# A fused attention and feed-forward layer on eight cores: the fold loaded whole ahead of x, and rstd put onto products instead of x

## The chip, the cores and the metric

The kernel runs on one Trainium2 chip, on 8 cores at once, all with the same program and each with its own data. The time is the device time of the slowest core, in microseconds (us). Engines are named as the profile names them: PE (TensorE, matmuls; PEld its weight loads), DVE (VectorE), ACT (ScalarE), POOL (GpSimd), SP (SyncE, which here issues nearly all DMAs).

## What is computed

```python
xn = (x - mean(x)) / sqrt(var(x) + 1e-5)           # x: 2 batches, 2048 tokens, 512 wide; no gain, no offset
qf, kf = xn @ Wq.T, xn @ Wk.T                       # rank 64; all 16 heads share the scores
attn = softmax(qf @ kf.T)                           # over the 2048 tokens of the batch
s = (attn @ (xn @ Wv.T)) @ Wo.T
ffn = (silu(xn @ w_gate.T) * (xn @ w_up.T)) @ w_down.T     # 2048 hidden
out = x + s * silu(ffn)
```

All heads have the same weights, so s = attn @ xn @ VO with VO = Wv.T @ Wo.T, a 512x512 matrix. The kernel makes it first (the **fold**).

## The kernel before

Each core owns 512 tokens: four tiles of 128 tokens by 512. It attends over the 2048 tokens of its batch: its own four tiles and twelve others. Products of TensorE take float32 values as a pair: a rounded copy (`_hi`, type fp32r) and the rest (`_lo` = whole - hi). A product is then three matmuls, hi by hi, hi by lo and lo by hi (`SPLIT`); a helper `triple` issues them (L347). ScalarE makes nearly all rounded copies (`copy`, L568), VectorE the rests (`rest`, L707).

**The start.** SP's queue loads, in this order: the fold's weights (`fold_whole`, from `wvo`; four blocks j of Wv and Wo; block 0 in halves, blocks 1 and 2 whole), the four own tiles of x (`xn_whole`), the last fold block in three pieces, the gate and up weights of chunk 0, and so on. TensorE multiplies fold block 0 (`fold_first`) and blocks 1 and 2 (`fold_part`, L380, three groups of four matmuls each) as split pairs, and the last block as plain float32 (`fold_whole_part`, L354, two matmul records for each of four products). Meanwhile VectorE takes the statistics of the own tiles (`BN_STATS`, printed as BATCH_NORM_STATS2, L728, and the aggregate L876), makes rstd = 1/sqrt(var + eps) from ScalarE's square root (L747 to L750) and normalizes each tile (L756: minus mean, times rstd). TensorE transposes the four tiles (`turn`, L387, sixteen matmuls), three fold products before them and one after. ScalarE and VectorE split the transposed x into `xt_own`; `first_gate` (L442) is the first product with it and starts the loop.

**The loop.** The 2048 hidden columns are 16 chunks c. Of each, TensorE computes gate (`gate`, L347), up (`up`, L475) and, one chunk late, the down product of c-1. ScalarE takes the silu of the gate from PSUM (L672), VectorE multiplies by the up product (L918, `gated_whole`), and both split that for the down product. SP loads the gate and up weights of a chunk (`gu_whole`) when an up product has freed their buffer; ScalarE rounds them to `gu_hi`, VectorE makes `gu_lo`. Everything else of the layer is laid beside these steps by a table: `put(stage, indices, places...)` hangs a stage's steps on (chunk, GATE, UP, DOWN or REST), and each engine goes through the stages of a place in the order of the table. So queries and keys (L407), scores (L426), the row maxima (`find_max`), the exponentials (from chunk `EXP_AT`) and the split of the other tiles (`split_xn`) run inside the loop. The other twelve tiles get their rstd from a guess on VectorE and three Newton steps on GpSimd (L332 to L335), which has no other work after it has made the identity matrix (L316) and constants.

**The end.** After chunk 15 comes the attention product (L521), p by xn for 16 tiles, the product with VO, the division by the sums (L945, times silu of the feed-forward result) and the residual.

## Time and profile before

| | us |
|---|---|
| median of 3 runs | 227.76 (227.70 to 228.62) |
| the profiled execution | 228.1 |
| its span on the slowest core (core 2) | 226.6 |
| its span on the other seven | 225.2 to 226.1 |
| PE, DVE, ACT, POOL busy on core 2 | 220.1, 159.4, 113.9, 4.3 |

The span runs from the first to the last instruction of a core; the execution's own time is 1.5 us longer. The profile page describes core 2. The granted clock is that of TensorE as the chip's throttle allowed it, 1.00 for 2.4 GHz and 0.50 for 1.2 GHz.

### The profile page before, as it was taken

The page shows a single profiled execution, that of the slowest core. Times are in us where ns is not written, and L with a number is a line of the kernel's source. Part 1 is how long each engine was busy: PE and PEld are TensorE (multiplying, and loading weights), DVE is VectorE, ACT ScalarE, POOL GpSimd, SP SyncE. Part 2 cuts the span into 40 slices and gives each one's busy share as a digit, 9 for nine tenths or more (in the row PEclk, how much of TensorE's full clock was granted, in tenths as well). Part 3 has the DMA queues.
Part 4 walks back from the last instruction along what each step waited for, and adds up shares of the span by engine and source line. Part 5 has one row for each costly group of instructions (what it writes and reads, how often), then busy time and mean ns, then how long its engine had stood idle before and what let it go on. Part 6 is the DMA issues. An engine that isn't in the chain of part 4 may idle for free.

```text
span 226.6 us, 3437 instructions; the slowest of 8 cores (225.2 to 226.6 us)
## 1 busy us (share of the span) xinstructions
PE 220.1 (97%) x986; PEld 181.9 (80%) x986; DVE 159.4 (70%) x297; ACT 113.9 (50%) x199; POOL 4.3 (2%) x20
## 2 busy tenths in 40 slices
PE   7699999999999999999999999999999999999994
PEld 7576888888888888888888888888888888888883
DVE  2485997986995957588986674988620899962255
ACT  4205887554664556563344288474316999302200
POOL 1000000000005000000000000000000000000000
PEclk9969999999999999999999999999999999999999
DMA  6999987795214030504404412422103900000013
GB/s 145 257 311 306 344 234 307 197 250 204 77 64 137 5 139 1 142 0 140 136 15 130 139 33 108 142 85 57 46 0 97 276 0 1 0 3 0 0 46 139
DMA packets 10193, 26.69 MB, mean 118 GB/s; under 512 B 960, under 2 KB 1984, under 8 KB 9536
## 3 DMA queue, kind: packets, MB, share of 16 engines
q1 hardware_dynamic: 9744, 25.17, 35.7%
q10 hardware_dynamic: 432, 1.31, 1.8%
q8 instruction: 8, 0.13, 0.2%
q14 instruction: 9, 0.07, 0.1%
HBM read 24.38 MB, written 2.10 MB: 117 GB/s over the span
## 4 chain that ended last, share of the span: by engine, by line
PE 94%; DMA 3%; DVE 0%; SPq 0%; ACT 0%; issue 0%; DVEq 0%; ACTq 0%
PE ps L347 43%; PE ps L475 19%; PE ps L521 19%; PE ps L380 3%; PE ps L426 3%; DMA fold_whole<-wvo 3%; PE ps L407 2%; PE ps L354 2%; PE ps L442 1%; PE ps L387 1%; SPq L276 0%; ACT fold_hi L568 0%; DVE g L945 0%; DVE x_res L948 0%; PE ps L395 0%
## 5 line engine op out<-in xcount | busy, mean ns | idle before, releaser
L475 PE MATMUL ps<-xt_own,gu_hi 128*128 128x512 f32 x128 | 39.5, 390 | 0.0
L347 PE MATMUL ps<-xt_own,gu_hi 128*128 128x512 f32 x120 | 36.9, 389 | 0.0
L707 DVE TENSOR_TENSOR gu_lo<-gu_whole,gu_hi 128x512 fp32r<-128x512 f32 x32 | 21.9, 687 | 13.1 <-ACT gu_hi L568 13.1
L475 PEld LDWEIGHTS ps<-xt_own,gu_hi 128*128 128x128 f32 x128 | 23.9, 188 | 5.0 <-issue 0.2
L568 ACT ACTIVATE gu_hi<-gu_whole 128x512 fp32r<-128x512 f32 x32 | 19.1, 624 | 14.9 <-DMA gu_whole<-wgu 14.9
L347 PEld LDWEIGHTS ps<-xt_own,gu_hi 128*128 128x128 f32 x120 | 22.5, 188 | 4.7
L475 PE MATMUL ps<-xt_own,gu_lo 128*128 128x512 f32 x64 | 24.9, 389 | 0.0
L347 PE MATMUL ps<-down_hi,gated_hi 128*128 128x512 f32 x64 | 24.9, 389 | 0.0
L347 PE MATMUL ps<-down_lo,gated_hi 128*128 128x512 f32 x64 | 24.9, 389 | 0.0
L347 PE MATMUL ps<-down_hi,gated_lo 128*128 128x512 f32 x64 | 24.9, 389 | 0.0
L521 PE MATMUL ps<-p_hi,xn_hi 128*128 128x512 f32 x64 | 24.9, 389 | 0.0
L521 PE MATMUL ps<-p_lo,xn_hi 128*128 128x512 f32 x64 | 24.9, 389 | 0.0
L521 PE MATMUL ps<-p_hi,xn_lo 128*128 128x512 f32 x64 | 24.9, 389 | 0.0
L347 PE MATMUL ps<-xt_own,gu_lo 128*128 128x512 f32 x60 | 23.4, 389 | 0.0
L568 ACT ACTIVATE gated_hi<-gated_whole 128x512 fp32r<-128x512 f32 x16 | 10.1, 631 | 17.2 <-DVE gated_whole L918 15.5
L860 DVE TENSOR_TENSOR p_sum<-p_sum,p_whole 128x512 f32<-128x512 f32 x15 | 10.3, 685 | 9.9 <-ACT p_whole L622 9.9
L672 ACT ACTIVATE silu<-ps 128x512 f32<-128x512 f32 x16 | 9.6, 598 | 10.1 <-PE ps L347 9.9
L475 PEld LDWEIGHTS ps<-xt_own,gu_lo 128*128 128x128 f32 x64 | 12.0, 188 | 2.5
L347 PEld LDWEIGHTS ps<-down_lo,gated_hi 128*128 128x128 f32 x64 | 12.0, 188 | 2.5
L521 PEld LDWEIGHTS ps<-p_lo,xn_hi 128*128 128x128 f32 x64 | 12.0, 188 | 2.5
L347 PEld LDWEIGHTS ps<-down_hi,gated_lo 128*128 128x128 f32 x64 | 12.0, 188 | 2.5
L521 PEld LDWEIGHTS ps<-p_hi,xn_lo 128*128 128x128 f32 x64 | 12.0, 188 | 2.5
(127 smaller groups left out, 375.4 us busy)
## 6 DMA issues: line engine op xcount, KB each, us to landing
gu_whole<-wgu SPq DMA_DIRECT2D x16, 512.0 KB, 4.9
down_whole<-wdown SPq DMA_DIRECT2D x16, 256.0 KB, 3.3
xn_whole<-x SPq DMA_DIRECT2D x3, 1024.0 KB, 11.2
xr_whole<-xt SPq DMA_DIRECT2D x2, 1024.0 KB, 17.4
fold_whole<-wvo SPq DMA_DIRECT2D x2, 512.0 KB, 7.5
xn_whole<-x SPq DMA_DIRECT2D x4, 256.0 KB, 9.2
fold_scratch<-fold_out SPq DMA_DIRECT2D x1, 1024.0 KB, 6.2
xr_whole<-xt ACTq DMA_DIRECT2D x1, 1024.0 KB, 8.1
```

The source lines that it names most:

```text
L347: ins = mm(dst, stat(a), mov(b), start=(first and i == 0), stop=(last and i == 2))
L354: mm(ps[:, k, :], fold_whole[:, KD - 1, WV, k * P:(k + 1) * P], fold_whole[:, KD - 1, WO, :], start=False, stop=True).then_inc(fold_done, 1)
L380: mm(ps[:, k, :], fold[a][:, j, WV, k * P:(k + 1) * P], fold[b][:, j, WO, :], start=False, stop=False)
L387: one = nc.tensor.transpose(ps[:, TURN_BANKS[k], t * P:(t + 1) * P], xn_whole[:, t, k * P:(k + 1) * P], ident[:])
L407: last = mm(ps[:, B_SIDE, :], wkk[:, k, :], (xr_hi, xr_lo)[b][n % 2][:, k, :], start=(k == 0 and b == HI), stop=(k == KD - 1 and b == LO))
L426: last = mm(ps[:, B_SIDE + j % 2, :], keys[:, j * P:(j + 1) * P], qs[:, h, :], start=(h == HI), stop=(h == LO))
L475: last = mm(ps[:, B_UP, :], (gu_hi, gu_lo)[a][c % 2][:, 1, k, :], xt_own[:, b, k, :], start=(k == 0 and i == 0), stop=(k == KD - 1 and i = ...
L521: last = mm(ps[:, B_AX + k, :], xn[a][:, j, k * P:(k + 1) * P], p[b][:, j, :], start=(j == 0 and i == 0), stop=(j == TILES - 1 and i == 2))
L568: return nc.scalar.activation(dst, src, ACT.Copy)
L672: nc.scalar.activation(silu[:, c % 2, :], ps[:, GATE_BANK[c], :], ACT.Silu).then_inc(silu_done, 1)
L707: return nc.vector.tensor_tensor(dst, whole, first.bitcast(F32), ALU.subtract)
L860: nc.vector.tensor_tensor(p_sum[:], p_sum[:], p_whole[:, j, :], ALU.add).then_inc(summed, 1)
```

## The change

- **Own x only centred.** The four own tiles get minus mean, no longer times rstd, before they are transposed: GpSimd does tiles 0 to 2 (`centre`, L336 of the changed kernel), VectorE tile 3 (L805).
- **rstd as a row.** GpSimd improves rstd of the own tokens by one Newton step (`own_deviation`) and copies its 4 columns into place (`lay_out_rstd`, seven copies); VectorE transposes them to `rstd_row`, with the 512 own tokens along the row (`spread_rstd`). VectorE multiplies each gate product by it (`scale_gate`, L822), ScalarE's silu reads that result from SBUF instead of PSUM. The up product stays unscaled: rstd of a token is then a factor of the whole feed-forward result, and the last silu takes it as its scale. The queries get `rstd_row`, the scores of key tile j and the split exponentials p_hi and p_lo get rstd of tile j as ScalarE's scale or VectorE's third operand.
- **Other tiles.** They are no longer normalized ahead (the stage `norm` goes): the hi copy subtracts the mean (`neg_mean` as bias), the lo rest too.
- **The fold.** All four blocks are split; the last one is loaded whole, ahead of x. Twelve matmuls (`fold_split`) take the place of the float32 ones, nine before the transposes and three after. ScalarE rounds both parts of the last block.
- **Loads and banks.** The gate and up weights of chunk 0 come as two loads; the up product of chunk 0 has a PSUM bank of its own; a gate product waits for the scaling of the one before instead of the silu.
- **Order.** The table of `put` is new; in the chunks of `HIGH_FIRST` and `LOW_FIRST` the next gate weights are split ahead of the other work of the chunk.

```diff
+CENTRED_BY_POOL = 3
+HIGH_FIRST = (9, 11, 12, 13, 14,)
+LOW_FIRST = (9, 11, 13, 14,)
...
-put("shift", range(TILES), (8, UP), (9, GATE), (9, UP), (10, GATE), (11, GATE), (12, GATE), (13, GATE), (14, GATE))
-EXP_AT = 11
...
+put("scores", range(TILES), (6, UP), (6, DOWN), (7, GATE), (7, UP), (7, DOWN), (8, GATE), (8, UP), (8, DOWN))
+put("find_max", [0], (8, REST))
+put("shift", range(TILES), (9, UP), (9, REST), (10, UP), (10, DOWN), (11, UP), (12, UP), (13, UP), (14, UP))
+EXP_AT = 12
...
-put("split_xn", range(XN_BESIDE), *[(c, GATE) for c in range(8, HC)])
+put("split_xn", range(XN_BESIDE), (7, GATE), (8, GATE), (9, REST), (10, GATE), (10, DOWN), (11, GATE), (12, REST), (14, DOWN))
...
-            for j in range(1, KD - 1):
+            for j in range(1, KD):
                 load_wvo(j)
             for t in range(TT):
                 sp.dma_start(xn_whole[:, t, :], x[t]).then_inc(x_loaded[t], 16)
-            sp.dma_start(fold_whole[:, KD - 1, WO], wvo[KD - 1, :, WO]).then_inc(wvo_loaded[KD - 1], 16)
-            for i, half in enumerate(HALVES):
-                sp.dma_start(fold_whole[:, KD - 1, WV, half], wvo[KD - 1, :, WV, half]).then_inc(wv_last_loaded[i], 16)
-            load_gu(0)
+            for part in (GATE, UP):
+                sp.dma_start(gu_whole[0][:, part], wgu[0, :, part]).then_inc(gu_first_loaded[part], 16)
...
+            def centre(t):
+                pool.wait_ge(aggr_ready, t + 1)
+                nc.gpsimd.tensor_tensor(xn_whole[:, t, :], xn_whole[:, t, :], mv[:, t, 0:1].broadcast_to([P, DIM]),
+                                        ALU.subtract).then_inc(centred_pool, 1)
+            def own_deviation():
+                v, w, r = mv[:, 0:TT, 1], newton[:, 0:TT], rstd[:, 0:TT]
+                link(nc.gpsimd.tensor_scalar(var[:, 0:TT], v, EPS, None, ALU.add))
+                pool.wait_ge(own_guess, 1)
+                link(nc.gpsimd.tensor_tensor(w, r, r, ALU.mult))
+                link(nc.gpsimd.tensor_tensor(w, w, var[:, 0:TT], ALU.mult))
+                link(nc.gpsimd.tensor_scalar(w, w, -0.5, 1.5, ALU.mult, ALU.add))
+                nc.gpsimd.tensor_tensor(r, r, w, ALU.mult).then_inc(own_rstd, 1)
+            def lay_out_rstd():
+                pool.wait_ge(own_rstd, 1)
+                by_quad = own_cols[0:QUAD, :].rearrange("p (t q) -> p q t", q=QUADS)
+                for q in range(QUADS):
+                    nc.gpsimd.tensor_copy(by_quad[:, q, :], rstd[q * QUAD:(q + 1) * QUAD, 0:TT]).then_inc(own_cols_ready, 1)
+                pool.wait_ge(own_cols_ready, QUADS)
+                for q in range(1, QUADS):
+                    nc.gpsimd.tensor_copy(own_cols[q * QUAD:(q + 1) * QUAD, :], own_cols[0:QUAD, :]).then_inc(own_cols_ready, 1)
...
+            for t in range(CENTRED_BY_POOL):
+                centre(t)
+            pool.wait_ge(aggr_ready, TT)
+            own_deviation()
+            lay_out_rstd()
...
-            def fold_whole_part(k):
-                pe.wait_ge(wvo_loaded[KD - 1], 16)
-                pe.wait_ge(wv_last_loaded[k // 2], 16)
...
-            def fold_part(j, i):
+            def fold_split(j, i, blocks):
                     pe.wait_ge(wo_hi_ready, j + 2)
-                    pe.wait_ge(wv_hi_ready, j + 2)
-                else:
-                    pe.wait_ge(wvo_lo, 2 * j + 2 + i)
-                for k in range(KD):
-                    mm(ps[:, k, :], fold[a][:, j, WV, k * P:(k + 1) * P], fold[b][:, j, WO, :],
-                       start=False, stop=False)
+                    if j < KD - 1:
+                        pe.wait_ge(wv_hi_ready, j + 2)
+                    else:
+                        pe.wait_ge(last_wv_hi, 1)
+                elif a == LO:
+                    pe.wait_ge(wv_lo, j)
+                else:
+                    pe.wait_ge(wo_lo, j)
+                for k in blocks:
...
             def turn(t):
-                pe.wait_ge(xn_ready, t + 1)
+                if t < CENTRED_BY_POOL:
+                    pe.wait_ge(centred_pool, t + 1)
+                else:
+                    pe.wait_ge(centred_dve, t - CENTRED_BY_POOL + 1)
...
-                wait(pe, silu_done, c)
+                if GATE_BANK[c - 1] == B_GATE:
+                    pe.wait_ge(gate_scaled, c)
...
-                wait(pe, mul_done, c)
+                if c == 0:
+                    pe.wait_ge(fold_copied, 2)
+                elif UP_BANK[c - 1] == B_UP:
+                    pe.wait_ge(mul_done, c)
...
-                    fold_part(j, i)
-            for k in range(KD - 1):
-                fold_whole_part(k)
+                    fold_split(j, i, range(KD))
+            for i in range(3):
+                fold_split(KD - 1, i, range(KD - 1))
             for t in range(TT):
                 turn(t)
-            fold_whole_part(KD - 1)
+            for i in range(3):
+                fold_split(KD - 1, i, [KD - 1])
...
-                copy(p_hi[:, j, :], p_whole[:, j, :]).then_inc(p_hi_ready, 1)
+                nc.scalar.activation(p_hi[:, j, :], p_whole[:, j, :], ACT.Copy, scale=rstd[:, j:j + 1]
...
+                if j < TT:
+                    copy(xn_hi[:, j, :], xn_whole[:, j, :]).then_inc(xn_hi_ready, 1)
+                else:
+                    act.wait_ge(neg_mean_ready, 1)
+                    nc.scalar.activation(xn_hi[:, j, :], xn_whole[:, j, :], ACT.Identity, bias=neg_mean[:, j:j + 1]
+                                         ).then_inc(xn_hi_ready, 1)
...
-            for j in range(1, KD - 1):
+            for j in range(1, KD):
                 act.wait_ge(wvo_loaded[j], 16)
+                if j == KD - 1:
+                    copy(fold_hi[:, j, WV], fold_whole[:, j, WV]).then_inc(last_wv_hi, 1)
                 copy(fold_hi[:, j, WO], fold_whole[:, j, WO]).then_inc(wo_hi_ready, 1)
+            for k in range(2):
+                store_fold(k)
             act.wait_ge(aggr_ready, TT)
             nc.scalar.activation(std[:], mv[:, 0:TT, 1], ACT.Sqrt, bias=eps_col[:, 0:1]).then_inc(std_ready, 1)
-            store_fold(0)
             split_gu(0, GATE)
-            split_gu(0, UP)
             for k in range(KD):
                 turn(k)
+            split_gu(0, UP)
             act.wait_ge(wqk_loaded, 16)
             copy(wqk_hi[:], wqk_whole[:]).then_inc(wqk_hi_ready, 1)
...
             for c in range(HC):
+                if c in HIGH_FIRST:
+                    split_gu(c + 1, GATE)
                 beside(stages, (c, GATE))
-                act.wait_ge(gate_done, c + 1)
-                wait(act, mul_done, c - 1)
-                nc.scalar.activation(silu[:, c % 2, :], ps[:, GATE_BANK[c], :], ACT.Silu).then_inc(silu_done, 1)
-                if 0 < c < HC - 1:
+                act.wait_ge(gate_scaled, c + 1)
+                nc.scalar.activation(silu[:, c % 2, :], silu[:, c % 2, :], ACT.Silu).then_inc(silu_done, 1)
+                if 0 < c < HC - 1 and c not in HIGH_FIRST:
                     split_gu(c + 1, GATE)
...
+                nc.scalar.activation(g[:, t, :], ps[:, t, :], ACT.Silu, scale=rstd[:, t:t + 1]).then_inc(g_ready, 1)
...
+            def centre(t):
+                dve.wait_ge(aggr_ready, t + 1)
+                nc.vector.tensor_scalar(xn_whole[:, t, :], xn_whole[:, t, :], mv[:, t, 0:1], None, ALU.subtract
+                                        ).then_inc(centred_dve, 1)
...
-            def normalize(t):
-                if t >= TT:
-                    dve.wait_ge(newton_done, NEWTON_STEPS)
-                nc.vector.tensor_scalar(xn_whole[:, t, :], xn_whole[:, t, :], mv[:, t, 0:1], rstd[:, t:t + 1],
-                                        ALU.subtract, ALU.mult).then_inc(xn_ready, 1)
+                nc.vector.reciprocal(rstd[:, 0:TT], std[:]).then_inc(own_guess, 1)
+            def spread_rstd():
+                dve.wait_ge(own_cols_ready, 2 * QUADS - 1)
+                nc.vector.transpose(rstd_row[:].rearrange("p (b i) -> p b i", i=QUAD),
+                                    own_cols[:].unsqueeze(2).broadcast_to([P, QUADS * TT, QUAD])).then_inc(rstd_row_ready, 1)
+            def scale_gate(c):
+                dve.wait_ge(gate_done, c + 1)
+                dve.wait_ge(rstd_row_ready, 1)
+                wait(dve, mul_done, c - 1)
+                nc.vector.tensor_tensor(silu[:, c % 2, :], ps[:, GATE_BANK[c], :], rstd_row[:], ALU.mult
+                                        ).then_inc(gate_scaled, 1)
...
+                nc.vector.scalar_tensor_tensor(p_lo[:, j, :], p_whole[:, j, :], rstd[:, j:j + 1],
+                                               p_hi[:, j, :].bitcast(F32), ALU.mult, ALU.subtract).then_inc(p_lo_ready, 1)
...
+                    dve.wait_ge(last_wv_hi, 1)
+                rest(fold_lo[:, j, WV], fold_whole[:, j, WV], fold_hi[:, j, WV]).then_inc(wv_lo, 1)
+                dve.wait_ge(wo_hi_ready, j + 2)
+                rest(fold_lo[:, j, WO], fold_whole[:, j, WO], fold_hi[:, j, WO]).then_inc(wo_lo, 1)
+            for t in range(TT):
                 statistics(t)
-                aggregate(t - 1)
-            aggregate(TT - 1)
-            own_deviation()
-            for t in range(TT):
-                normalize(t)
+                aggregate(t)
+                if t >= CENTRED_BY_POOL:
+                    centre(t)
+            guess_own()
...
+            spread_rstd()
             split_gu(1, GATE)
-            split_gu(1, UP)
             for c in range(HC):
+                if c in LOW_FIRST:
+                    split_gu(c + 1, GATE)
                 beside(stages, (c, GATE))
-                if 0 < c < HC - 1:
+                scale_gate(c)
+                if c == 0:
+                    split_gu(1, UP)
+                elif c < HC - 1 and c not in LOW_FIRST:
                     split_gu(c + 1, GATE)
                 beside(stages, (c, UP))
                 dve.wait_ge(up_done, c + 1)
```

VectorE at the start, before: the rests of fold block 2, then statistics (BN_STATS) and aggregates (BN_AGGR), rstd, and the normalization of the own tiles.

```order
L707 TENSOR_TENSOR fold_lo<-fold_whole,fold_hi 128x512 x2
L728 BN_STATS stats<-xn_whole 128x6 x2
L876 BN_AGGR mv<-stats 128x2
L728 BN_STATS stats<-xn_whole 128x6
L876 BN_AGGR mv<-stats 128x2
L728 BN_STATS stats<-xn_whole 128x6
L876 BN_AGGR mv<-stats 128x2 x2
L747 RECIPROCAL rstd<-std 128x4
L748 SCALAR_TENSOR_TENSOR newton<-rstd 128x4
L749 SCALAR_TENSOR_TENSOR newton<-mv,newton 128x4
L750 SCALAR_TENSOR_TENSOR rstd<-newton,rstd 128x4
L756 TENSOR_SCALAR xn_whole<-xn_whole,mv,rstd 128x512 x4
```

The same place in the changed kernel:

```order
L766 TENSOR_TENSOR fold_lo<-fold_whole,fold_hi 128x512 x4
L787 BN_STATS stats<-xn_whole 128x6
L955 BN_AGGR mv<-stats 128x2
L787 BN_STATS stats<-xn_whole 128x6
L955 BN_AGGR mv<-stats 128x2
L787 BN_STATS stats<-xn_whole 128x6
L955 BN_AGGR mv<-stats 128x2
L787 BN_STATS stats<-xn_whole 128x6
L955 BN_AGGR mv<-stats 128x2
L805 TENSOR_SCALAR xn_whole<-xn_whole,mv 128x512
L810 RECIPROCAL rstd<-std 128x4
L766 TENSOR_TENSOR gu_lo<-gu_whole,gu_hi 128x512
```

Two rests more stand ahead of the statistics, each tile is aggregated at once, and three of four centrings, as well as the steps from the reciprocal to rstd, are gone from here.

GpSimd in the changed kernel, from the identity matrix to the Newton steps of the other tiles; before, `L332 TENSOR_TENSOR newton<-rstd 128x12` followed the first row directly.

```order
L323 AFFINE_SELECT ident<-ident 128x128
L336 TENSOR_TENSOR xn_whole<-xn_whole,mv 128x512 x3
L342 TENSOR_SCALAR var<-mv 128x4
L344 TENSOR_TENSOR newton<-rstd 128x4
L345 TENSOR_TENSOR newton<-newton,var 128x4
L346 TENSOR_SCALAR newton<-newton 128x4
L347 TENSOR_TENSOR rstd<-rstd,newton 128x4
L354 COPY own_cols<-rstd 32x4 x4
L357 COPY own_cols<-own_cols 32x16 x3
L364 TENSOR_TENSOR newton<-rstd 128x12
```

Centring, the Newton step of the own rstd and its laying out now stand there, and the other tiles' Newton steps are queued behind them.

VectorE in chunks 14 and 15, before; the two rows L918 are the products of chunk 14 and of chunk 15:

```order
L707 TENSOR_TENSOR xn_lo<-xn_whole,xn_hi 128x512
L707 TENSOR_TENSOR gu_lo<-gu_whole,gu_hi 128x512
L756 TENSOR_SCALAR xn_whole<-xn_whole,mv,rstd 128x512
L918 TENSOR_TENSOR gated_whole<-ps,silu 128x512
L707 TENSOR_TENSOR gu_lo<-gu_whole,gu_hi 128x512
L707 TENSOR_TENSOR down_lo<-down_whole,down_hi 128x512
L756 TENSOR_SCALAR xn_whole<-xn_whole,mv,rstd 128x512
L707 TENSOR_TENSOR gated_lo<-gated_whole,gated_hi 128x512
L756 TENSOR_SCALAR xn_whole<-xn_whole,mv,rstd 128x512
L707 TENSOR_TENSOR xn_lo<-xn_whole,xn_hi 128x512
L918 TENSOR_TENSOR gated_whole<-ps,silu 128x512
```

The changed kernel from the scaling of gate 14 to that of gate 15; just ahead of the first row stands `L766 TENSOR_TENSOR gu_lo<-gu_whole,gu_hi`, the low half of the gate weights of chunk 15:

```order
L822 TENSOR_TENSOR silu<-ps,rstd_row 128x512
L923 TENSOR_TENSOR p_whole<-p_whole,max_row 128x512 x2
L1001 TENSOR_TENSOR gated_whole<-ps,silu 128x512
L766 TENSOR_TENSOR gu_lo<-gu_whole,gu_hi 128x512
L766 TENSOR_TENSOR down_lo<-down_whole,down_hi 128x512
L944 SCALAR_TENSOR_TENSOR xn_lo<-xn_whole,mv,xn_hi 128x512
L766 TENSOR_TENSOR gated_lo<-gated_whole,gated_hi 128x512
L933 TENSOR_TENSOR p_sum<-p_sum,p_whole 128x512
L935 SCALAR_TENSOR_TENSOR p_lo<-p_whole,rstd,p_hi 128x512
L933 TENSOR_TENSOR p_sum<-p_sum,p_whole 128x512
L935 SCALAR_TENSOR_TENSOR p_lo<-p_whole,rstd,p_hi 128x512
L822 TENSOR_TENSOR silu<-ps,rstd_row 128x512
```

The scalings (L822) are new, three normalizations (L756) are gone, and sums and rests of the exponentials (L933, L935) stand ahead of the scaling of gate 15.

## Rows read from the trace of the kernel before

**Rows 1.** page, part 1: busy us, share of the span, instructions; core 2

```profile
PE 220.1 (97%) x986; PEld 181.9 (80%) x986; DVE 159.4 (70%) x297; ACT 113.9 (50%) x199; POOL 4.3 (2%) x20
```

**Rows 2.** stretches, core 2: stretch, us, busy (x), granted clock, DMA share, GB/s

```profile
12.20:14.00 1.80, 1.80 (x6) 1.34 (x5) 1.80 (x5) 0.00 (x0) 0.00 (x0) 0.50 1.03 294
22.40:223.40 201.00, 200.95 (x899) 166.50 (x897) 146.57 (x266) 107.21 (x188) 3.44 (x12) 1.00 0.32 103
```

**Rows 3.** chain that ended last, core 2: start, us, what

```profile
9.93 7.32 PE ps L380 x24
17.25 2.58 PE ps L354 x6
19.82 1.75 PE ps L387 x16
...
22.43 2.78 PE ps L442 x12
```

**Rows 4.** spans and mean granted clocks of the cores

```profile
core 0: 225.5 us, clock 0.998
...
core 2: 226.6 us, clock 0.992
...
core 7: 226.1 us, clock 1.000
```

**Rows 5.** timeline, core 7, PE: start, us, line, out<-in, [idle before]

```profile
9.94 1.17 PE L380 MATMUL ps<-fold_hi 128*128 128x512 f32 x4 [1.89 <-ACT fold_hi L568]
...
16.49 2.81 PE L354 MATMUL ps<-fold_whole 128*128 128x512 f32 x6 [0.85 <-DMA fold_whole<-wvo]
...
21.56 0.58 PE L442 MATMUL ps<-xt_own,gu_hi 128*128 128x512 f32 x1
```

**Rows 6.** chain that ended last, core 7

```profile
6.51 9.84 DMA fold_whole<-wvo
...
21.91 2.76 PE ps L442 x12
```

**Rows 7.** timeline, core 2, DVE at the start

```profile
12.54 1.28 DVE L728 BATCH_NORM_STATS2 stats<-xn_whole 128x6 f32<-128x512 f32 x2
13.73 0.16 DVE L876 BATCH_NORM_AGGREGATE mv<-stats 128x2 f32<-128x6 f32 x1
...
17.13 1.92 DVE L756 TENSOR_SCALAR xn_whole<-xn_whole,mv,rstd 128x512 f32<-128x512 f32 x4
```

**Rows 8.** timeline, core 2, weights of chunk 15 and its gate product

```profile
155.63 1.16 ACT L568 ACTIVATE gu_hi<-gu_whole 128x512 fp32r<-128x512 f32 x2 [2.40 <-DMA gu_whole<-wgu]
...
156.37 0.69 DVE L707 TENSOR_TENSOR gu_lo<-gu_whole,gu_hi 128x512 fp32r<-128x512 f32 x1 [0.62 <-ACT gu_hi L568]
...
157.75 0.61 PE L347 MATMUL ps<-xt_own,gu_hi 128*128 128x512 f32 x2
```

**Rows 9.** timeline, core 2, POOL and DVE beside it

```profile
1.64 0.29 POOL L316 TENSOR_SCALAR_AFFINE_SELECT ident<-ident 128x128 f32<-128x128 f32 x1 [0.20 <-POOL ident L314]
...
68.80 0.68 DVE L707 TENSOR_TENSOR gu_lo<-gu_whole,gu_hi 128x512 fp32r<-128x512 f32 x1
...
69.09 0.46 POOL L335 TENSOR_TENSOR rstd<-rstd,newton 128x12 f32<-128x12 f32 x1
...
69.41 0.70 DVE L707 TENSOR_TENSOR down_lo<-down_whole,down_hi 128x512 fp32r<-128x512 f32 x1
...
71.03 0.21 POOL L335 TENSOR_TENSOR rstd<-rstd,newton 128x12 f32<-128x12 f32 x1
```

**Rows 10.** groups by form, DVE, core 2: busy us, mean ns, idle before

```profile
L945 DVE SCALAR_TENSOR_TENSOR g<-ps,rinv,g 128x512 f32<-128x512 f32 x3 | 2.2, 749 | 3.8 <-PE ps L347 3.8
```

**Rows 11.** timeline, core 0, first gate, and around gate 12

```profile
20.88 0.58 PE L442 MATMUL ps<-xt_own,gu_hi 128*128 128x512 f32 x1
...
129.96 1.15 ACT L568 ACTIVATE gu_hi<-gu_whole 128x512 fp32r<-128x512 f32 x2 [2.42 <-DMA gu_whole<-wgu]
...
132.07 0.62 PE L347 MATMUL ps<-xt_own,gu_hi 128*128 128x512 f32 x2
```

152 lines of the change are left out of this document (82 added, 70 removed).

## The prediction

> **What bounds the kernel now.** I read the busy shares first: TensorE is busy for 97% of the span [rows 1]. A busy share can hide waits between matmuls, so I take the stretches next: from 22.4 to 223.4 us TensorE is busy 200.95 of 201 us at the full granted clock [rows 2]. There is nothing to gain inside that stretch, and a wait that the change puts there costs in full. What is left is the start, up to the first gate product. There the chain of waits of the slowest core [rows 3] is: 24 split fold matmuls in 7.32 us, plain float32 fold matmuls (six in 2.58, so 0.43 each, eight in all), 16 transposes in 1.75, then the first gate, twelve in 2.78. In the middle of it that core fell from the full clock to the lower of its two levels (granted 0.50 from 12.2 to 14.0 us [rows 2]): at the later spacing, 0.23 us, 24 matmuls would be 5.5 us, so this cost some 1.8 us of matmul time. Cores 0 and 7 kept their clock [rows 4]. Core 7 is the next slowest and stands for the undisturbed ones: its matmuls on the second fold block begin at 9.94, later it idles 0.85 us for the last fold tile [rows 5], whose load ends at 6.51 + 9.84 = 16.35 [rows 6], and its first gate begins at 21.56 [rows 5].
>
> The profiled execution took 228.1 us, 1.5 more than its span of 226.6. The median shown is 227.76, close to 226.1 + 1.5 = 227.6: I take it that a usual run is set by a core like 7, and the profiled one by core 2's clock.
>
> **The start, step by step (core 7).** The same 2.5 MB of fold and own x are loaded, only the last fold tile now ahead of x. So the last x tile should land where the last fold tile did, at 16.35, the x tiles 0.9 us apart (0.26 MB at the 294 GB/s of [rows 2]), and the last fold tile at 16.35 - 3.6 = 12.75.
>
> - TensorE. Eight float32 matmuls (8 x 0.43 = 3.44) become twelve split ones (12 x 0.227 = 2.72): 0.72 us less. Nine of them come before the transposes and need no x: 9.94 + 33 x 0.227 = 17.4. Four tiles of transposes (0.44 each) and three matmuls (0.68) would then start the gate at 19.85, if x were there.
> - VectorE. On core 2 it begins its statistics at 12.54 [rows 7]. It now takes two more differences, each after ScalarE's rounded copy (0.74 from a load to the first difference, [rows 8], then 0.6 apart [rows 9]): 12.75 + 0.74 + 1.2 = 14.7. Per tile of x: 0.64 statistics, a 0.1 handoff that the old order covered with the next tile, 0.1 more for the aggregate [rows 7]: 0.85. So tile 0 is aggregated at 15.5, tile 3 at 18.1 (it landed at 16.35, so the load is not late), and VectorE has centred tile 3 at 18.7.
> - GpSimd. It centres tiles 0 to 2 one after another from 15.5. No row shows GpSimd on 512 elements. The nearest is its select on 128 elements, 0.29 us [rows 9]; its products of 12 elements take 0.21 to 0.46. Bound from below: 0.5, the select's time and little more. From above: if half of the 0.21 were for 12 elements, 4 us. I take four times the select row, 1.2 us. The 0.46 row overlaps a VectorE operation with two SBUF inputs, the 0.21 row does not [rows 9]; from 15 to 19 us VectorE runs statistics and one centring, with one large input each, so I add nothing. Tile 2 is then centred at 15.5 + 3.6 = 19.1.
> - The rest: tiles 2 and 3 are transposed by 19.15 + 0.88 = 20.0, three matmuls follow, and the first gate starts at 20.7 instead of 21.56: 0.85 us earlier. Last is now GpSimd, 0.85 behind TensorE.
>
> The Trainium skill (GPSIMD Engine Reference, sections "Elementwise — side-by-side cycle accounting" and "Engine selection") speaks against this step: elementwise work belongs on VectorE, since GpSimd is 1.96 times slower with two inputs. An estimate from its factor and the 0.68 us of VectorE would be 1.33 us a tile and a gate 0.4 us later than mine; no row of before shows it.
>
> The rest of rstd costs nothing at the start. A square root, a reciprocal, five small GpSimd operations and seven small copies (twelve at 0.21 and their handoffs, after 19.1) end near 23, and VectorE wants the row 3.5 us after the gate's start, at 24.2. Queued behind that wait on VectorE is the low half of gate 1, needed at 26.2. The cover is 1.2 us. If all twelve took the 0.46 of a contended row [rows 9] it would be gone, and gate 1 1.8 us late; VectorE's differences there read PSUM, which the 0.21 rows bear, so I leave it out.
>
> **The loop.** TensorE's work is unchanged. VectorE gains 16 scalings of the gate product (0.6 each, 9.6 us) and loses 16 normalizations (four take 1.92, so 0.48 each, 7.7 [rows 7]); it was busy 146.6 of 201 us [rows 2], so there is room on average. ScalarE's silu now follows VectorE instead of TensorE. 28 of VectorE's differences get a third operand; such a row has 749 ns [rows 10] against 680, so 0.06 each, hidden where there is room. A bank of its own for chunk 0's up product removes a wait that costs nothing now.
>
> The price lies in the handoffs: gate c+1 must wait until gate c is scaled, and in chunks 9, 11, 13 and 14 VectorE takes the low half of the next gate weights ahead of that scaling. I followed the queue at three places.
> - Chunk 14. 0.74 us after the load VectorE starts [rows 8]; the difference and the scaling (0.60 + 0.69) end 2.03 after landing. On core 2 the load lands 157.75 - 155.63 = 2.12 before the gate [rows 8]. It just fits.
> - Chunk 11 has one more difference between the two: 2.69. On core 0 the load lands 132.07 - 129.96 = 2.11 before the gate [rows 11]: TensorE would wait 0.6 there. On the others the load has more lead.
> - Chunk 15. From that low half in chunk 14 on, thirteen VectorE operations stand before the scaling of gate 15 (ten at 0.60, three at 0.66: 8.0), then come scaling, silu and product with handoffs, 2.1: together 10.1. On core 2 this starts 1.38 before gate 15, and so ends 8.7 after it; the attention wants it after gate, up and down, 36 x 0.227 = 8.16. On core 2 it is 0.5 us late, on a core whose load lands 0.5 earlier it is level.
>
> In chunks 1 to 8 each step came out 0.4 us or more ahead, closest at gate 2.
>
> **Sum.** Core 7: 226.1 - 0.85 = 225.25. Core 2 with its clock kept would start the gate where core 7 does; its chain has the gate at 22.43, core 7's at 21.91 [rows 3, 6], so it gains 0.85 + 0.52, and loses 0.5: 226.6 - 0.87 = 225.7. Core 0, whose gate stood at 20.88 [rows 11], gains 0.2 to 0.5 and loses 0.6: 225.7. Slowest 225.65, plus 1.5: **227.15 us**, 0.6 below the median. For the profiled execution itself, with the clock lost again: 226.6 - 0.72 + 0.5 = 226.4, so 227.9 against its 228.1.
>
> **Rivals.**
> 1. *Nothing waits.* GpSimd takes 0.9 us or less, so TensorE is the bound at the start, and the loads land early in the loop. The gate starts at 19.85, 1.7 less: 225.9; with 0.2 to 0.7 for cores that begin their fold later or wait a little, 226.1 to 226.6. For it: the 0.5 us waits hang on two handoffs of two cores. Against: those cores set the time.
> 2. *GpSimd is the bound.* The gate starts at 17.1 + 3 x one centring; from 1.5 us on it starts later than the 21.56 of now. At 2.1 us it is 23.4: 1.85 later, 229.4. For it: the upper bound is 4 us. Against: the select row.
> 3. *VectorE's queue becomes the bound of the loop.* In chunks 9 to 14 the scaling has 0.1 to 0.9 us to spare. If it runs 0.5 us late in four of them, 2 us of waits come on top: 229.1. Against: the gaps of VectorE stand just ahead of the next weights.
> 4. *A core loses its clock again*, as core 2 did: 227.9. The idle stretch ahead of 9.94 stays.
> 5. *The gate doesn't move*, as x lands 0.8 us or more later behind the fold than assumed: 228.
>
> **How the numbers follow.** Forecast (226.65 to 227.6) 0.38; rival 1 0.27; rival 2 0.10; rival 3 0.11; rival 4 0.08; rival 5 0.06. A measurement of this kernel can tell about 0.5% (1.14 us) from no change, so faster means under 226.6, slower over 228.9. Rival 1 is faster, and the forecast's low edge touches it: 0.30. The forecast and rivals 4 and 5: same 0.50. Rivals 2 and 3, less their mild forms: slower 0.20. The range, 226.1 to 228.8, leaves out the strong forms of rivals 2 and 3.
>
> **What would show it.** The first gate at 20.3 to 21 on cores 7 and 2; GpSimd rows of 1.0 to 1.4 us; no idle time of TensorE before the transposes but some before the third tile's; in the loop TensorE idle for under 0.7 us a core, before gate 12 and before the first attention matmul. I am wrong if TensorE's idle time after the first gate passes 1 us, or a centring takes over 1.5 us.

## The result, and the profile after

| | before | changed |
|---|---|---|
| ratio, changed to before (95% interval) | | 1.0147 (1.0092 to 1.0202) |
| executions of the changed kernel, us | | 230.6 to 233.4, the profiled one 231.57 |
| span of the slowest core, profiled execution | 226.6 | 230.0 |
| start of the first gate product, mean of 8 cores | 21.15 | 20.31 |
| first gate to first attention product, mean (smallest to largest) | 143.87 (143.83 to 143.98) | 147.15 (145.39 to 148.75) |
| first attention product to the end | 60.6 to 60.7 | 60.6 to 60.9 |

The change made the kernel 1.5% slower, some 3.4 us, where 0.6 us faster had been forecast. (Both kernels have executions in which the cores of a die run some 8% longer at a lower clock; every ratio here leaves those out.) The table splits the time at two points: the start of the first gate product (L442 before, L482 after) and of the first attention product (L521, L566). The start became 0.84 us shorter (0.6 without core 2, whose clock fell there only in the trace of before), the end stayed, and the loop between them, in which TensorE never waited before [rows 2], became 3.3 us longer and different from core to core.

The spans of the changed kernel, by core:

```profile
core 0: 229.7 us, clock 0.993
...
core 2: 226.5 us, clock 1.000
core 3: 229.9 us, clock 0.993
core 4: 228.3 us, clock 1.000
...
core 7: 230.0 us, clock 0.993
```

Cores 0, 3 and 7 are the slowest and also the ones with a lower mean clock. The chain that ended last on core 7, changed kernel, shows what they have in common:

```profile
48.20 9.73 DMA gu_whole<-wgu
...
58.01 0.64 ACT gu_hi L613
...
58.74 0.70 DVE gu_lo L766
...
59.69 4.37 PE ps L384 x12
64.06 2.95 PE ps L519 x12
```

Before the gate product of chunk 4 (gate 4 for short) TensorE waits for the weights: their load took 9.7 us. The twelve matmuls behind the wait take 4.37 us instead of 2.7 (12 at 0.227). The timeline of the same core (start, us, what) has the reason in its second row:

```profile
48.20 1.35 SPq L271 DMA_DIRECT2D gu_whole<-wgu  x1
49.05 0.34 ACTq L633 DMA_DIRECT2D xr_whole<-xt  x1
...
58.01 1.15 ACT L613 ACTIVATE gu_hi<-gu_whole 128x512 fp32r<-128x512 f32 x2 [2.38 <-DMA gu_whole<-wgu]
...
59.69 0.47 PE L384 MATMUL ps<-xt_own,gu_hi 128*128 128x512 f32 x1 [2.01 <-DVE gu_lo L766]
```

Here are the rows of the kernel before that answer to them, core 7:

```profile
44.91 0.34 ACTq L585 DMA_DIRECT2D xr_whole<-xt  x1
...
49.13 0.38 SPq L262 DMA_DIRECT2D gu_whole<-wgu  x1
...
54.92 0.64 ACT L568 ACTIVATE gu_hi<-gu_whole 128x512 fp32r<-128x512 f32 x1 [0.40 <-DMA gu_whole<-wgu]
```

The 1 MB load of the third set of 512 tokens of the transposed x (`load_x [3]`, on ScalarE's queue) went out 4.2 us ahead of the 0.5 MB of weights of chunk 4, which SP's queue loads, and those landed after 5.7 us. The change's table moved it, in two lines that the shortened diff further up does not show:

```diff
-put("load_x", [3], (2, UP))
+put("load_x", [3], (3, GATE))
```

Now it goes out 0.85 us behind them (0.4 to 0.9 on the eight cores). The weights land 7.9 to 10.0 us after their issue (before 5.6 to 6.2), and TensorE waits 0.2 to 2.3 us before gate 4. The two loads land together, within 0.5 us of each other on every core. The DMA issues of core 7 (queue, KB, us to landing):

```profile
gu_whole<-wgu SPq DMA_DIRECT2D x1, 512.0 KB, 9.7
xr_whole<-xt ACTq DMA_DIRECT2D x1, 1024.0 KB, 8.4
```

The clock, in stretches of core 7, changed kernel (columns as in [rows 2]):

```profile
57.00:60.00 3.00, 0.99 (x5) 0.52 (x4) 1.26 (x3) 1.99 (x4) 0.00 (x0) 1.00 0.19 42
60.00:61.00 1.00, 1.00 (x6) 0.82 (x5) 1.00 (x3) 0.17 (x1) 0.00 (x0) 0.99 0.88 338
61.00:64.00 3.00, 3.00 (x9) 2.35 (x8) 3.00 (x6) 0.63 (x1) 0.00 (x0) 0.50 0.28 116
64.00:66.00 2.00, 2.00 (x10) 1.62 (x9) 1.40 (x3) 0.50 (x1) 0.00 (x0) 0.90 0.02 4
```

TensorE idles 2.0 us, starts again at the full clock, and 1.3 us later falls to 0.50, the lower of its two levels, for some 3.4 us: 9 matmuls in 3 us, not 13. Of core 7's 4.6 extra us in the loop, 2.2 are the wait with the restart of the first matmul, 0.8 two smaller waits, and the rest, 1.6, the clock. Cores 0 and 3 (waits of 1.95) lost it as well; core 4, with the longest wait, 2.26, did not.

The smaller waits: 0.3 us before gate 11, 0.2 before gate 12 on core 1, 0.34 to 0.37 before the keys of set 3 on five cores, 0.24 at the scores on core 0, and 0.66 and 0.34 before the first attention product on cores 3 and 7.

The start gained about what was forecast. Core 7, changed kernel, GpSimd and VectorE:

```profile
14.91 0.69 DVE L787 BATCH_NORM_STATS2 stats<-xn_whole 128x6 f32<-128x512 f32 x1
...
18.39 0.18 DVE L955 BATCH_NORM_AGGREGATE mv<-stats 128x2 f32<-128x6 f32 x1
18.69 0.66 DVE L805 TENSOR_SCALAR xn_whole<-xn_whole,mv 128x512 f32<-128x512 f32 x1
```

```profile
16.03 3.04 POOL L336 TENSOR_TENSOR xn_whole<-xn_whole,mv 128x512 f32<-128x512 f32 x3 [14.10 <-DVE mv L955]
```

Three centrings take 3.04 us, 1.0 each; the first gate begins at 20.82.

### The profile page after: what moved, and what is told of

Read it like the earlier page. It is cut to its first block, busy times and chain, and to the rows that moved or that the text cites. A ratio compares the mean times of both kernels' runs of the same rounds, so it can differ in the third digit from the quotient of the medians.

```text
span 230.0 us, 3488 instructions; the slowest of 8 cores (226.4 to 230.0 us)
## 1 busy us (share of the span) xinstructions
PE 221.3 (96%) x990; PEld 182.7 (79%) x990; DVE 166.2 (72%) x300; ACT 117.7 (51%) x201; POOL 11.4 (5%) x35
## 4 chain that ended last, share of the span: by engine, by line
PE 85%; DMA 9%; DVE 2%; POOL 1%; issue 1%; SPq 1%; ACT 1%; DVEq 0%; ACTq 0%; POOLq 0%
PE ps L384 41%; PE ps L566 19%; PE ps L519 18%; DMA fold_whole<-wvo 4%; DMA gu_whole<-wgu 4%; PE ps L466 3%; PE ps L447 2%; PE ps L482 1%; POOL xn_whole L336 1%; DVE fold_lo L766 1%; PE ps L427 0%; SPq L278 0%; SPq L285 0%; DVE gu_lo L766 0%; PE ps L415 0%
## 5 line engine op out<-in xcount | busy, mean ns | idle before, releaser
L384 PE MATMUL ps<-xt_own,gu_hi 128*128 128x512 f32 x120 | 38.1, 399 | 2.1 <-DVE gu_lo L766 2.0
L519 PE MATMUL ps<-xt_own,gu_hi 128*128 128x512 f32 x128 | 39.7, 392 | 0.0
L766 DVE TENSOR_TENSOR gu_lo<-gu_whole,gu_hi 128x512 fp32r<-128x512 f32 x32 | 21.9, 684 | 18.5 <-ACT gu_hi L613 18.5
L384 PEld LDWEIGHTS ps<-xt_own,gu_hi 128*128 128x128 f32 x120 | 22.8, 192 | 7.6 <-issue 2.9
L731 ACT ACTIVATE silu<-silu 128x512 f32<-128x512 f32 x16 | 10.1, 632 | 35.7 <-DVE silu L822 35.7
L519 PEld LDWEIGHTS ps<-xt_own,gu_hi 128*128 128x128 f32 x128 | 24.2, 190 | 5.1
L566 PE MATMUL ps<-p_hi,xn_hi 128*128 128x512 f32 x64 | 25.0, 390 | 0.3 <-issue 0.3
L519 PE MATMUL ps<-xt_own,gu_lo 128*128 128x512 f32 x64 | 24.9, 389 | 0.0
L566 PE MATMUL ps<-p_lo,xn_hi 128*128 128x512 f32 x64 | 24.9, 389 | 0.0
L566 PE MATMUL ps<-p_hi,xn_lo 128*128 128x512 f32 x64 | 24.9, 389 | 0.0
L384 PE MATMUL ps<-xt_own,gu_lo 128*128 128x512 f32 x60 | 24.0, 401 | 0.0
L933 DVE TENSOR_TENSOR p_sum<-p_sum,p_whole 128x512 f32<-128x512 f32 x15 | 10.3, 684 | 9.2 <-ACT p_whole L672 9.2
L566 PEld LDWEIGHTS ps<-p_hi,xn_hi 128*128 128x128 f32 x64 | 12.0, 188 | 3.2 <-issue 0.7
L384 PEld LDWEIGHTS ps<-down_hi,gated_hi 128*128 128x128 f32 x64 | 12.0, 188 | 2.6
L566 PEld LDWEIGHTS ps<-p_lo,xn_hi 128*128 128x128 f32 x64 | 12.0, 188 | 2.5
```

The source lines that it names most:

```text
L384: ins = mm(dst, stat(a), mov(b), start=(first and i == 0), stop=(last and i == 2))
L519: last = mm(ps[:, UP_BANK[c], :], (gu_hi, gu_lo)[a][c % 2][:, 1, k, :], xt_own[:, b, k, :], start=(k == 0 and i == 0), stop=(k == KD - 1 a ...
L566: last = mm(ps[:, B_AX + k, :], xn[a][:, j, k * P:(k + 1) * P], p[b][:, j, :], start=(j == 0 and i == 0), stop=(j == TILES - 1 and i == 2))
L731: nc.scalar.activation(silu[:, c % 2, :], silu[:, c % 2, :], ACT.Silu).then_inc(silu_done, 1)
L766: return nc.vector.tensor_tensor(dst, whole, first.bitcast(F32), ALU.subtract)
L933: nc.vector.tensor_tensor(p_sum[:], p_sum[:], p_whole[:, j, :], ALU.add).then_inc(summed, 1)
```

## The experiments

The loop figures below are those of the table: first gate to first attention product, mean of the cores of the run's own profiled execution.

### First set: the load's place, and who centres

**e1.** The changed kernel, one entry moved. ScalarE reaches (3, UP) only after it has rounded the gate weights of chunk 4.

```diff
-put("load_x", [3], (3, GATE))
+put("load_x", [3], (3, UP))
```

> The changed kernel with one entry moved: the 1 MB load of x set 3 (load_x [3], on ScalarE's queue) stands at (3, UP), behind ScalarE's rounding of the gate weights of chunk 4, so it can be issued only after those have landed, not beside them. Theory A (that load, issued 0.4 to 0.9 us behind the gate and up weights of chunk 4, holds them back): those weights land in under 7 us instead of 9.7, TensorE does not wait before gate 4 (it waited 0.2 to 2.3 us), no core falls to the lower clock there; core 7 loses 2.0 us of wait and some 1.9 of clock, slowest span near 226, time 227.0 to 227.8, ratio to before 0.995 to 1.0. Rival B (the weights are late because the whole loop now runs earlier against its loads, or because VectorE's queue is late): the wait before gate 4 stays at 1 us or more and the time stays over 230.

Measured: ratio 1.0061 (1.0016 to 1.0107). No core waits before gate 4, the clock fall behind it is gone, the weights land after 4.3 to 6.1 us, and the loop is 146.05. That speaks against rival B, though the time of the profiled execution, 230.95 us, is over 230 as B had it. The time did not come down to that of before, as theory A had it: the load now goes out at 54.7 to 56.6 us and is still running when the weights of chunk 5 are issued, and five cores wait 0.2 to 0.8 us before gate 5; the keys of set 3 wait up to 0.5 and the first attention product up to 0.9.

**e2 and e3.** The kernel before, with the load at (3, GATE) and at (3, UP).

```diff
-put("load_x", [3], (2, UP))
+put("load_x", [3], (3, GATE))     # e3: (3, UP)
-put("split_x", range(2 * KD, 3 * KD), (3, GATE), (3, UP))
+put("split_x", range(2 * KD, 3 * KD), (4, GATE), (4, UP))
-put("keys", [3], (4, GATE))
-put("keys_split", [3], (4, UP))
+put("keys", [3], (4, DOWN))
+put("keys_split", [3], (4, REST))
```

> The kernel before with the load of x set 3 moved from (2, UP) to (3, GATE), as in the changed kernel, and the work on that set moved behind it (its splits to chunk 4, GATE and UP, its keys to (4, DOWN)); nothing else of the change. Theory A: the load now goes out beside the weights of chunk 4, TensorE waits 0.2 to 2.3 us before gate 4 on most cores and 1 to 4 cores fall to the lower clock after it; the time is 2 to 4 us over before, ratio 1.01 to 1.02. Rival B: the rest of the change is needed for the wait; the time stays within 0.5% of before.

> As the run before in this set (the kernel before, work on x set 3 in chunk 4), but with the load at (3, UP), behind the rounding of the gate weights of chunk 4. Theory A: no wait before gate 4, the time within 0.5% of before, or up to 1 us more if the splits of set 3 wait for their load in chunk 4. If moving the splits and keys were the cause, and not the load's place, it is as slow as with the load at (3, GATE), ratio 1.01 or more.

Measured: e2 1.0384 (1.0311 to 1.0458); there is no ratio for e3. Both were badly built: the rests of the keys now stand behind a normalization that waits for GpSimd's Newton steps, and the scores wait for them on every core. Core 0 of e2:

```profile
76.24 1.19 PE L426 MATMUL ps<-qs,keys 128*128 128x512 f32 x2 [4.48 <-DVE keys L707]
```

So their times say nothing on the load. One thing they do say: in e2 the weights landed 5.7 to 8.2 us after issue, and only core 1 waited before gate 4, 0.46 us. That spoke for rival B and stayed open until f1.

**e4.** e1 (so the load is at (3, UP) here too), with VectorE centring all four own tiles.

```diff
-CENTRED_BY_POOL = 3
+CENTRED_BY_POOL = 0
```

> The changed kernel with the load of x set 3 at (3, UP) and all four own tiles centred by VectorE (CENTRED_BY_POOL 0), to price GpSimd's part. By the trace of the changed kernel VectorE needs 0.9 us a tile for statistics and aggregate and 0.6 for a centring: from 14.9 on core 7 the fourth tile is centred at 20.9, the first gate starts at 22.1 instead of 20.8; on cores whose VectorE starts at 14.2 at 21.4 instead of 20.3. So 1.1 to 1.3 us slower than the same kernel with GpSimd's centring, ratio to before 1.0 to 1.006. Rival: if GpSimd and VectorE slow each other, or GpSimd's 1.0 us a tile is the bound, the loss is under 0.5 us.

There is no ratio for e4; its start can be read on cores 4 to 7. The first gate is at 22.34 in the mean, e1's at 21.13, so 1.2 us later, as expected. That figure is partly luck: in e4 tile 0 was aggregated 0.5 us sooner, and core 6 lost its clock just ahead of its first gate. From the start of the first aggregate (L955) to the first gate it is cleaner, 5.12 us on cores 4 to 7 of e1 and 6.58 on cores 4, 5 and 7 of e4: GpSimd's part is worth 1.5 us. VectorE's first aggregate and the first gate, core 4 of e1:

```profile
16.04 0.18 DVE L955 BATCH_NORM_AGGREGATE mv<-stats 128x2 f32<-128x6 f32 x1
...
21.15 0.45 PE L482 MATMUL ps<-xt_own,gu_hi 128*128 128x512 f32 x1
```

and core 4 of e4:

```profile
15.75 0.18 DVE L955 BATCH_NORM_AGGREGATE mv<-stats 128x2 f32<-128x6 f32 x1
...
18.71 0.18 DVE L955 BATCH_NORM_AGGREGATE mv<-stats 128x2 f32<-128x6 f32 x1
19.00 0.49 DVE L805 TENSOR_SCALAR xn_whole<-xn_whole,mv 128x512 f32<-128x512 f32 x1
19.40 0.69 DVE L787 BATCH_NORM_STATS2 stats<-xn_whole 128x6 f32<-128x512 f32 x1
...
22.33 0.47 PE L482 MATMUL ps<-xt_own,gu_hi 128*128 128x512 f32 x1
```

### Second set: what is left without the collision

**e5.** The load on SP's queue, right behind the weights of chunk 4.

```diff
-put("load_x", [3], (3, GATE))
...
+                if c == 4:
+                    sp.wait_ge(keys_done, 1)
+                    sp.dma_start(xr_whole[1][:], xt[2]).then_inc(xr_loaded[1], 16)
```

> The changed kernel with the 1 MB load of x set 3 taken from ScalarE's queue and put on SP's, right behind the gate and up weights of chunk 4, so that it runs after them and before those of chunk 5. Theory A (both the wait before gate 4 and, with the load at (3, UP), the one before gate 5 come from this load running beside gate weights): neither gate waits, weights of chunk 4 land in 6 to 7 us; first gate to first attention product takes 144.2 to 145.5 us on all cores (143.9 before, 145.4 to 148.8 changed); ratio to before 0.993 to 1.002. Rival B (transfers inside that stretch are late whatever the queue): a wait of 0.5 us or more stays before gate 4 or 5 on several cores.

**e6.** e5, and three entries moved.

```diff
-HIGH_FIRST = (9, 11, 12, 13, 14,)
+HIGH_FIRST = (9, 10, 11, 12, 13, 14,)
...
-put("split_p", range(EXP_BESIDE), (EXP_AT + 1, REST), (EXP_AT + 2, REST))
+put("split_p", range(EXP_BESIDE), (EXP_AT + 1, REST), (EXP_AT + 3, UP))
...
-put("split_xn", range(XN_BESIDE), (7, GATE), (8, GATE), (9, REST), (10, GATE), (10, DOWN), (11, GATE), (12, REST), (14, DOWN))
+put("split_xn", range(XN_BESIDE), (7, GATE), (8, GATE), (9, REST), (10, GATE), (10, DOWN), (11, UP), (12, REST), (14, DOWN))
```

> The same, and three entries of the order moved to clear VectorE's and ScalarE's queues ahead of the handoffs: chunk 10 joins HIGH_FIRST, the split of an x tile at (11, GATE) goes to (11, UP), and two of the four splits of exponentials go from (14, REST) to (15, UP), behind the scaling of gate 15. Expected: the waits before gate 11 (0.3 to 0.5), gate 12 (0.2 to 0.4) and the first attention product (0.3 to 0.9) go; first gate to attention 143.9 to 144.5 on every core, 0.5 to 1.2 us faster than with the load alone moved, ratio 0.990 to 0.997. If instead the scaling itself is the bound, they reappear at neighbouring gates and nothing is gained.

**e7.** e5 without the scaling of the gate products; it leaves the factor rstd out of them.

```diff
-                scale_gate(c)
...
-                act.wait_ge(gate_scaled, c + 1)
-                nc.scalar.activation(silu[:, c % 2, :], silu[:, c % 2, :], ACT.Silu).then_inc(silu_done, 1)
+                act.wait_ge(gate_done, c + 1)
+                wait(act, mul_done, c - 1)
+                nc.scalar.activation(silu[:, c % 2, :], ps[:, GATE_BANK[c], :], ACT.Silu).then_inc(silu_done, 1)
```

> The changed kernel with the load on SP's queue and the scaling of the gate products left out (no factor rstd on them, silu reads PSUM, the next gate waits for the silu, as before the change). If the remaining waits of the loop come from the handoff gate, VectorE's scaling, next gate, they go here: first gate to attention 143.9 to 144.3 us on all cores. If they come from late weights, the waits before gates 11 and 12 stay as with the scaling.

**e8.** The changed kernel unaltered.

> The changed kernel unaltered, beside the others on the same chip. Expected as in its first trace: TensorE waits 0.2 to 2.3 us before gate 4 on all cores or nearly all, one to three cores fall to the lower clock after the longest waits, ratio to before 1.01 to 1.02, and 1.5 to 2.5% over the version with the load on SP's queue.

Measured, all on one chip:

| | ratio to before | loop | waits left |
|---|---|---|---|
| e8, changed | 1.0163 (1.0137 to 1.0188) | 147.34 | gate 4 on all cores, 0.3 to 2.3; the small ones |
| e5, load behind the weights | none | 145.64 | none before gates 4 and 5; keys of set 3 up to 0.4; gates 11 to 14 up to 0.5; attention up to 0.6 |
| e6, three entries moved | 1.0066 (1.0048 to 1.0083) | 145.66 | keys of set 3 up to 0.5; gates 11, 12 and 14 up to 0.6; attention up to 0.8 |
| e7, no scaling | 1.0047 (1.0025 to 1.0068) | 145.10 | 0.6 to 0.8 before gate 1; later one of up to 0.6 on four cores |

The result repeats (e8). e5 bears out theory A on the waits: on SP's queue behind the weights the same load, issued 0.5 to 1.4 us after them, leaves no wait before gates 4 and 5. The weights landed after 4.8 to 7.5 us (6 to 7 expected), and set 3 at least 2.4 us behind them. Core 0 of e5:

```profile
gu_whole<-wgu SPq DMA_DIRECT2D x1, 512.0 KB, 7.5
xr_whole<-xt SPq DMA_DIRECT2D x1, 1024.0 KB, 8.9
```

The forecast of the loop, 144.2 to 145.5 on all cores, missed: it went from 144.5 to 147.4, and the profiled execution took 231.15 us, e8's 232.30. e5's mean loop is 1.7 us under that of e8 and still 1.8 us over the 143.87 of before, and e7 says whose that rest is: without the scaling the waits before gates 11 to 13 and before the attention are gone. Its own loss, before gate 1, comes from the silu that waits for ScalarE's first work there; less that (0.88), its loop is 144.2 (143.9 to 144.3 expected). So most of the rest, 1.4 of 1.8 us, is the handoff gate, scaling, next gate. e6 was to clear it and moved the waits instead: with chunk 10 in `HIGH_FIRST` the x tile at (10, GATE) waits for ScalarE, ScalarE for a landing, and the scaling stands behind both; and at (15, UP) VectorE stands idle 0.84 us for ScalarE's p_hi ahead of the product of chunk 15.

### Third set: the handoffs, and the price of the load alone

**e9.** e5 and `LOW_FIRST` empty, so that VectorE scales before it takes the low half.

```diff
-LOW_FIRST = (9, 11, 13, 14,)
+LOW_FIRST = ()
```

> The changed kernel with the load on SP's queue behind the weights of chunk 4, and LOW_FIRST empty: VectorE scales the gate product first in every chunk and takes the low half of the next gate weights after it. Theory (a scaling queued behind a difference that waits for a landing is what TensorE waits for before gates 12, 14 and 15): those waits (0.2 to 0.6 us with the load alone moved) go; gate 11 (0.3) and the first attention product (0.2 to 0.8) stay; first gate to attention 144.3 to 145.3 us. Rival (VectorE simply has too much to do there): they stay in size.

Measured: 1.0052 (1.0015 to 1.0089), loop 145.96, over the 144.3 to 145.3 expected and no better than e5's. Neither the theory nor the rival held in full. The waits before gates 13 and 14 are gone (I had named 12, 14 and 15), but the one before gate 12 grew, to 0.4 to 1.9 us on seven cores. Core 5:

```profile
131.32 0.64 ACT L615 ACTIVATE gu_hi<-gu_whole 128x512 fp32r<-128x512 f32 x1 [4.48 <-DMA gu_whole<-wgu]
131.86 0.71 ACT L686 ACTIVATE xn_hi<-xn_whole,neg_mean 128x512 fp32r<-128x512 f32 x1
132.67 0.75 DVE L946 SCALAR_TENSOR_TENSOR xn_lo<-xn_whole,mv,xn_hi 128x512 fp32r<-128x512 f32 x1 [2.95 <-ACT xn_hi L686]
133.34 0.68 DVE L824 TENSOR_TENSOR silu<-ps,rstd_row 128x512 f32<-128x512 f32 x1
133.94 0.68 DVE L768 TENSOR_TENSOR gu_lo<-gu_whole,gu_hi 128x512 fp32r<-128x512 f32 x1
```

It was not the low half ahead of the scaling that mattered there, but anything ahead of it that waits for a landing: here the x tile at (11, GATE), whose rounded copy ScalarE makes behind the weights.

**e10.** e9, and every such step moved behind the scaling.

```diff
-HIGH_FIRST = (9, 11, 12, 13, 14,)
+HIGH_FIRST = (9, 10, 11, 12, 13, 14,)
...
-put("split_x", range(2 * KD, 3 * KD), (4, DOWN), (4, REST))
+put("split_x", range(2 * KD, 3 * KD), (4, UP), (4, DOWN))
...
-put("split_p", range(EXP_BESIDE), (EXP_AT + 1, REST), (EXP_AT + 2, REST))
+put("split_p", range(EXP_BESIDE), (EXP_AT + 1, REST), (EXP_AT + 3, REST))
...
-put("split_xn", range(XN_BESIDE), (7, GATE), (8, GATE), (9, REST), (10, GATE), (10, DOWN), (11, GATE), (12, REST), (14, DOWN))
+put("split_xn", range(XN_BESIDE), (7, GATE), (8, GATE), (9, REST), (10, UP), (10, DOWN), (11, UP), (12, REST), (14, DOWN))
```

> The same, and: chunk 10 in HIGH_FIRST, the x tiles split at (10, GATE) and (11, GATE) go to UP of the same chunks, the last two beside splits of exponentials go from (14, REST) to (15, REST), the splits of x set 3 to (4, UP) and (4, DOWN). No step that waits for a landing or for ScalarE stands ahead of a scaling. Expected: no wait over 0.2 us between the first gate and the end; first gate to attention 143.9 to 144.4 us on all cores; time 0.3 to 1.3 us below before on the same chip, ratio 0.994 to 1.000. If the start gained nothing on this chip, the ratio is 1.000 to 1.003.

**e11.** The kernel before, for its trace on this chip.

> The kernel before, unaltered, for its trace on the same chip: first gate at 20.7 to 22.1 us, first gate to attention 143.8 to 144.0 us on all cores, as in its first trace. The first gates of the other kernels here against these give the gain of the start: 0.7 to 0.9 us in the mean of the cores.

**e12.** e10 with the load back on ScalarE's queue at (3, GATE).

> As the version with all handoffs cleared, but with the load of x set 3 back on ScalarE's queue at (3, GATE), as in the changed kernel: the price of that one placement where nothing else waits. Expected: weights of chunk 4 land 8 to 10 us after their issue, TensorE waits 0.2 to 2.4 us before gate 4, one to four cores fall to the lower clock after waits of 1.9 us and more and lose 1.5 to 2 us more; 2 to 4 us slower than with the load behind the weights, ratio to before 1.008 to 1.018.

Measured, all on one chip: e10 0.997 (0.9943 to 0.9996), loop 143.94, six cores between 143.6 and 143.8; what waits are left are 0.28 before gate 4 on core 4 and 0.2 at the scores on two cores. It beats both kernels, if barely the one before. Its first gate is at 20.74 in the mean, e11's at 21.79: the start gains 1.05 us. e11 is as expected but for core 5, which waited 0.86 us with the up product of chunk 1 for the product of chunk 0 (the changed kernel gives chunk 0's up product a bank of its own, which ends this wait; the prediction had put it at nothing). The slowest core gains less, because it is one that lost its clock at the start, as core 0 did in e11 (first gates at 22.84 and 22.50). e10, the fastest and the two slowest cores:

```profile
core 3: 223.8 us, clock 1.000
core 4: 226.4 us, clock 1.000
...
core 7: 227.1 us, clock 0.992
```

e12 is 1.0101 (1.0049 to 1.0154): the one entry costs 1.3%, 3 us, where nothing else waits. Core 4 of e12:

```profile
47.49 1.29 SPq L271 DMA_DIRECT2D gu_whole<-wgu  x1
48.20 0.34 ACTq L633 DMA_DIRECT2D xr_whole<-xt  x1
...
58.01 1.15 ACT L613 ACTIVATE gu_hi<-gu_whole 128x512 fp32r<-128x512 f32 x2 [3.24 <-DMA gu_whole<-wgu]
```

```profile
59.69 0.77 PE L384 MATMUL ps<-xt_own,gu_hi 128*128 128x512 f32 x2 [2.72 <-DVE gu_lo L766]
```

The weights landed after 8.5 to 10.4 us on seven cores. On the eighth, core 6, they landed after 5.1 us with set 3 issued 0.3 us behind them, and it did not wait; why it was spared is open. Cores 1 and 4, with waits of 2.08 and 2.72, lost the clock behind gate 4.

### Fourth set: the load's place in the kernel before, and its distance

**f1 and f2.** The kernel before again, now with scores that don't wait; f1 has the load at (3, GATE), f2 at (2, UP) as before.

```diff
-put("load_x", [3], (2, UP))
+put("load_x", [3], (3, GATE))     # f1 alone
-put("split_x", range(2 * KD, 3 * KD), (3, GATE), (3, UP))
+put("split_x", range(2 * KD, 3 * KD), (4, GATE), (4, UP))
...
-put("keys", [3], (4, GATE))
-put("keys_split", [3], (4, UP))
-put("scores", range(TILES), (5, GATE), (5, UP), (5, DOWN), (6, GATE), (6, UP), (6, DOWN), (7, GATE), (7, UP))
+put("keys", [3], (4, DOWN))
+put("keys_split", [3], (4, DOWN))
+put("scores", range(TILES), (5, UP), (5, DOWN), (6, GATE), (6, UP), (6, DOWN), (7, GATE), (7, UP), (7, DOWN))
```

> The kernel before with the load of x set 3 at (3, GATE), its splits at (4, GATE) and (4, UP), its keys and their split at (4, DOWN), and the scores from (5, UP) to (7, DOWN), so that these do not wait for the keys as they did in the first such run. Theory C (the price belongs to the load's place alone, in any kernel with this loop): weights of chunk 4 land 8 to 10 us after issue, waits of 0.2 to 2.4 us before gate 4, 2 to 3 us slower than the same kernel with the load at (2, UP). Theory D (the old kernel bears it, as its weights landed after 5.8 to 8.3 us in the first such run): at most 0.5 us before gate 4 on one or two cores, no core at the lower clock there, the two within 0.3%.

> The partner of the run above: all the same moves in the kernel before, but the load of x set 3 left at (2, UP). Expected: no wait before gate 4; if the moved scores and keys cost nothing, the time of before within 0.4%; whatever they cost is in both.

Measured: f1 1.0079 (1.0055 to 1.0103), f2 1.0037 (1.0018 to 1.0056); f1 waits up to 0.8 us and f2 up to 1.4 us for the moved keys, so the pair counts, not either alone, and it gives the size only roughly (0.4%, or 1 us, by the ratios, 0.65 us by the mean loops, 145.27 and 144.62). In f1 the weights land after 5.7 to 9.2 us, in f2 after 4.9 to 6.4. Three cores of f1 wait before gate 4, 0.8 to 1.4 us; none of f2 does. Core 2 of f1:

```profile
59.42 0.70 PE L347 MATMUL ps<-xt_own,gu_hi 128*128 128x512 f32 x2 [1.44 <-DVE gu_lo L707]
```

Neither theory C nor D holds in full: the load's place does it in the old kernel too, but for 1 us instead of 3, and no core lost its clock behind gate 4. Why the weights land later in the changed kernel (9.1 us in the mean, f1 7.5) is open; in f1 the load went out 0.1 us ahead of them on five cores (landing after 6.8 to 8.9) and 0.6 to 0.8 behind on three (9.2, 6.1 and 5.7), in the changed kernel 0.4 to 0.9 behind.

**f3.** e12, but the load behind ScalarE's other steps at (3, GATE).

```diff
-put("load_x", [3], (3, GATE))
 put("keys", [1], (2, DOWN))
 put("keys_split", [1], (3, GATE))
 put("split_x", range(KD, 2 * KD), (2, REST), (3, GATE))
+put("load_x", [3], (3, GATE))
```

> The version with all handoffs cleared and the load of x set 3 on ScalarE's queue at (3, GATE), but behind ScalarE's other steps there (four rounded copies), so that it goes out 3 to 4 us after the weights of chunk 4 instead of 0.3 to 0.9. If what counts is that the load's transfers run beside those of the weights on another queue, most of the weights' 6 us are done by then: landing after 6 to 7.5 us, waits before gate 4 under 0.3 us, ratio to before 0.995 to 1.002. If any load on ScalarE's queue in this stretch is enough, the landing stays at 8.5 to 10 us and the ratio at 1.008 or more.

Measured: 0.9979 (0.9962 to 0.9997), loop 143.89. The load went out 2.1 to 2.6 us behind the weights, not 3 to 4. Core 0, with the two landings:

```profile
47.64 0.49 SPq L271 DMA_DIRECT2D gu_whole<-wgu  x1
...
49.83 0.33 ACTq L633 DMA_DIRECT2D xr_whole<-xt  x1
```

```profile
gu_whole<-wgu SPq DMA_DIRECT2D x1, 512.0 KB, 4.2
xr_whole<-xt ACTq DMA_DIRECT2D x1, 1024.0 KB, 6.4
```

```profile
54.04 0.63 ACT L731 ACTIVATE silu<-silu 128x512 f32<-128x512 f32 x1 [2.77 <-DVE silu L822]
54.58 1.14 ACT L613 ACTIVATE gu_hi<-gu_whole 128x512 fp32r<-128x512 f32 x2
```

When ScalarE is through with the silu, the weights are there: they landed after 3.7 to 6.1 us on the eight cores (6 to 7.5 expected). The same engine's queue, the same chunk, 2 us later: 1.2% less than e12, each against the kernel before on its own chip. So ScalarE's queue alone does no harm. Nor does a short distance alone: in e7 the load went out 0.5 us behind the weights on their own queue, and they landed after 3.5 to 6.5 us. The weights were held back where both came together, a load on the other queue and issued within 1 us of them. The landings differ in kind: held back, both loads landed within 0.5 us of each other (changed kernel, all cores); in e5, e7, e10 and f3 set 3 landed 2.4 us or more behind the weights. That the transfers are then served side by side is a reading of this, not shown.

## Why the prediction was wrong

**The step that failed** is the last sentence on the loop: "In chunks 1 to 8 each step came out 0.4 us or more ahead, closest at gate 2." No row stands behind it; the queues were followed at three places, all in chunks 11 to 15. The table moved a DMA issue, `load_x [3]`, from (2, UP) to (3, GATE), and no term of the sum, no rival and no bound spoke of it: its cost stood at nothing. It cost 3 us of the slowest core's time (e12 against e10; 1.95 in the mean loop), made of a wait before gate 4, up to 2.3 us in the changed kernel and 2.7 in e12, and of 1.6 us of clock behind it on three cores of the changed kernel and two of e12. The diff had it in plain sight, though the lines that I showed leave it out. The trace of before had the numbers to see the risk: 0.5 MB of weights landing in 5.7 us with the 1 MB load 4.2 us ahead of them, and 3.6 us from that landing to gate 4 at 58.45.

**The second miss** is the size of the handoffs, the term of 0.5 us. Waits "under 0.7 us a core" were in fact 0.8 to 1.8 us (gate 4 and the clock taken off); e5 and e7 put 1.4 us on the scaling (145.6 against 144.2). Chunks 14 and 15 were followed rightly: the attention waited 0.66 and 0.34 us on two cores (0.5 forecast for one). In chunk 11 the chain of 2.69 us was right (VectorE's scaling ended 2.7 us after the landing on core 1), the wait was 0.2 there and none on core 0, for which 0.6 was forecast. Missed were gate 11, behind chunk 10, which is in neither list (0.3 on all cores), and the keys of set 3 (0.35).

**The terms that held.**

- *The start*: forecast for core 7 20.7, 0.85 us earlier; measured 20.82 there, 0.74 earlier. Its last fold tile landed at 12.88 (12.75 forecast), VectorE's statistics began at 14.91 (14.7).
- *GpSimd's centring*: the total was right by luck. The estimate of 1.2 us, four times an unlike row, was too long by 0.2 a tile; tile 0 was ready 0.5 later than forecast; so tile 2 was centred at 19.07 (19.1). TensorE waited 0.17 and 0.37 us for GpSimd on core 7, not 0.85. Rival 2 falls. The Trainium skill (GPSIMD Engine Reference, "Elementwise — side-by-side cycle accounting") with its factor gave an estimate of 1.33 us. The trace is below it, since the factor was put on VectorE's 0.68 us for a difference of two tiles; VectorE's own centring takes 0.49 in e4, and 1.0 is about twice that. Whether the work is better on VectorE is another matter: e4 shows that there, where VectorE had no time free, it costs 1.5 us.
- *rstd as a row*: hidden, as forecast. The last small copy ended at 23.24 on core 7, and no wait before gate 1 or 2 appeared.
- *The clock*: rival 4 had it only for the start. It fell in the loop, behind the new wait.

Two figures beside the sum are off and enter nothing: fold and own x are 3.1 MB (four blocks of 0.5 and four tiles of 0.26), not 2.5, and the upper bound for GpSimd comes to 4.6 us by its own working, not 4.

**The rivals.** What happened is nearest to rival 3, slower by waits inside the loop, but in good part for another reason. In the mean of the cores the load and the handoffs share the 3.3 us about evenly (the load 1.7 by e8 against e5, the handoffs 1.8 by e5 against before). On the slowest core the load weighs more, 3.8 of 4.6 us on core 7, since the clock falls behind its wait. The sign of being wrong that the prediction named came true: TensorE idled over 1 us after the first gate on seven of eight cores. The two that pulled the forecast down, "nothing waits" and the forecast itself, held 0.65 of the chance; e10 and f3, at 0.997 and 0.998 of before, are kernels as the forecast described one.

## What to carry to other kernels

When a table or an order is rewritten, list every DMA issue that it moves, and for each what is on the way at its new time and who waits for that. A transfer of twice the bytes on another queue, issued within a microsecond behind the one that the bound engine needs next, took that one's slack of more than three microseconds here; issued two microseconds later, or on the same queue behind it, it cost next to nothing. A handoff that the bound engine waits for (here the scaling) must have nothing ahead of it in its engine's queue that itself waits for a landing. A wait on TensorE is priced with its clock: here 2 us of idling mostly cost 1.6 more.

## What the runs showed of the hardware that was not expected

- Of two loads issued 0.3 to 1.0 us apart on different queues the earlier one was not served first: 0.5 MB needed 7.9 to 10.4 us with the 1 MB behind it on 23 of 24 cores (changed kernel, e8, e12), 4.3 to 6.1 with no such load near (e1), and 3.7 to 6.1 when it came 2.1 to 2.6 us later (f3). On one queue, 0.5 to 1.6 us behind, it did next to no harm (e5, e7, e10: 3.5 to 8.0 us, one wait of 0.28).
- The granted clock fell 0.5 to 1.4 us after work had begun again, not in the idle time, and stayed at the lower level for some 3.4 us. Waits of 1.95 to 2.7 us before gate 4 did it on seven of eight cores (changed kernel, e8, e12), one of 2.26 did not.
- GpSimd's subtraction of 128x512 elements took 1.0 us beside VectorE's statistics. VectorE's own centring took 0.66 us when it began while GpSimd's last one still ran (changed kernel) and 0.49 with GpSimd idle (e4); the statistics took 0.69 in both.
